# Up weights of two expert layers issued by SyncE, next to the slot rows, in place of ScalarE

**Profile.** How to read it: one execution, slowest core, us unless ns; L and a number is a source line. 1 busy time by engine, 2 the same in 40 slices (tenths; PEclk the granted TensorE clock), 3 DMA queues, 4 the chain that set the end, 5 groups by cost and what they waited for, 6 DMA issues and landing times. The chain is left out here.

```text
span 474.5 us, 7879 instructions
## 1 busy us (share of the span) xinstructions
PE 326.1 (69%) x1751; PEld 235.9 (50%) x1752; DVE 285.9 (60%) x1028; ACT 187.6 (40%) x397; POOL 203.7 (43%) x313
## 2 busy tenths in 40 slices
PE   3666999999654887776720499999840088888910
PEld 2544555565343676565620245444440088888910
DVE  1999785247778467767778880007778134444507
ACT  3779374154321056767762412212420123333400
POOL 2022020100777846777852430000577536766830
PEclk9989899999955578989975589999955579999965
DMA  8697440320114444555405046000173656766635
GB/s 290 262 370 272 167 178 0 111 68 1 46 51 118 102 126 134 155 145 143 121 17 176 0 161 194 0 1 0 38 223 107 168 154 214 228 223 221 202 94 188
DMA packets 50591, 64.91 MB, mean 137 GB/s; under 512 B 7332, under 2 KB 38481, under 8 KB 48512
## 3 DMA queue, kind: packets, MB, share of 16 engines
q1 hardware_dynamic: 33728, 39.57, 26.9%
q10 hardware_dynamic: 12096, 16.52, 10.6%
q0 software_dynamic: 4736, 8.47, 5.7%
HBM read 41.89 MB, written 12.94 MB: 116 GB/s over the span
## 5 line engine op out<-in xcount | busy, mean ns | idle before, releaser
L1187 PE MATMUL bank<-adjT,xagg 128*128 128x512 f32 x256 | 122.5, 607 | 2.3 <-DVE xagg L843 2.0
L505 POOL DMA_INDIRECT dispatched<-xmoe,pos x64 | 63.8, 997 | 101.9 <-DVE pos L932 83.6
L532 POOL DMA_INDIRECT expert_out<-slot_out,dest x84 | 85.6, 1019 | 19.2 <-issue 9.9
L1187 PEld LDWEIGHTS bank<-adjT,xagg 128*128 128x128 f32 x256 | 45.5, 194 | 39.7 <-issue 39.3
L1200 PE MATMUL bank<-ident,region 128*128 128x128 f32 x256 | 39.9, 303 | 20.3 <-DVE adjT L860 9.9
L1200 PEld LDWEIGHTS bank<-ident,region 128*128 128x128 f32 x256 | 34.1, 157 | 38.0 <-issue 28.2
L1321 PE MATMUL bank<-slotT,adjT 128*128 128x128 f32 x336 | 46.1, 282 | 0.0
L1310 PE MATMUL bank<-region,hbuf 128*128 x168 | 30.8, 309 | 18.5 <-ACT hbuf L726 14.6
L1321 PEld LDWEIGHTS bank<-slotT,adjT 128*128 128x128 f32 x336 | 42.6, 199 | 0.0
L1329 PE MATMUL bank<-ident,slot_in 128*128 128x128 f32 x84 | 24.4, 293 | 25.8 <-DMA slot_in<-dispatched 22.8
L1159 DVE TENSOR_TENSOR hbuf<-adjT,bank 128x256 f32<-128x256 f32 x42 | 17.7, 421 | 38.9 <-ACT adjT L783 36.9
(11 more groups left out here) (167 smaller groups left out, 484.8 us busy)
## 6 DMA issues: line engine op xcount, KB each, us to landing
region<-in_adj_dram SPq DMA_DIRECT2D x16, 1024.0 KB, 6.4
adjT<-region ACTq DMA_DIRECT2D x42, 256.0 KB
slot_in<-dispatched SPq DMA_DIRECT2D x84, 65.0 KB
region<-in_L_ffn_w_dram ACTq DMA_DIRECT2D x42, 128.0 KB, 2.1
region<-in_L_ffn_w_dram SPq DMA_DIRECT2D x2, 2048.0 KB, 11.1
dispatched<-fill_rows SPq DMA_DIRECT2D x32, 65.0 KB, 3.5
region<-expert_out SPq DMA_DIRECT2D x4, 512.0 KB, 5.6
adjT<-expert_out SPq DMA_DIRECT2D x4, 512.0 KB, 5.6
```

The lines of the kernel that those rows point to most:

```text
L505: G.indirect_dma_start(out=dispatched, out_offset=bass.IndirectOffsetOnAxis(ap=pos[:, k, t:t + 1], axis=0), in_=xmoe[:, t, :], in_offset=N ...
L532: G.indirect_dma_start(out=expert_out, out_offset=bass.IndirectOffsetOnAxis(ap=dest[:, h:h + 1], axis=0), in_=slot_out[:, h, :], in_offset ...
L1187: return [lambda j=j: T.matmul(bank[g][:], xagg[:, j, :], adjT[:, j, g * GW:(g + 1) * GW], start=(j == first), stop=(j == last)) for j in ...
```

**Starting point.**

| | before |
|---|---|
| time, median of 3 runs (us) | 476.1 |
| span of the profiled execution (us) | 474.5 |
| PE busy (us, share) | 326.1 (69%) |
| DVE busy | 285.9 (60%) |
| POOL busy | 203.7 (43%) |
| ACT busy | 187.6 (40%) |
| SyncE's DMA queue q1: packets, MB, share of 16 engines | 33728, 39.57, 26.9% |
| ScalarE's DMA queue q10: packets, MB, share | 12096, 16.52, 10.6% |

**Computes.**

```python
def _L0_ffn_ref(x, gate_w, gate_b, w1, b1, w2, b2, gamma, beta):   # K = 2 of E = 16, H = 128, F = 256
    topk_vals, topk_idx = jax.lax.top_k(x @ gate_w + gate_b, K)
    topk_w = jax.nn.softmax(topk_vals, axis=-1)
    h = jax.nn.relu(jnp.einsum('bsh,ehf->bsef', x, w1) + b1)
    expert_out = jnp.einsum('bsef,efh->bseh', h, w2) + b2
    ...                      # weighted sum of the two chosen experts, residual, layer norm

def _L1_ffn_ref(x, gate_w, gate_b, w1, w2, w3):
    ...                      # softmax gate, two experts of 16
    hidden = jax.nn.silu(jnp.einsum('bsd,edh->bseh', x, w1)) * jnp.einsum('bsd,edh->bseh', x, w2)
    expert_out = jnp.einsum('bseh,eho->bseo', hidden, w3)

x = x + _L0_gnn_ref(_layernorm(x), adj, L0_gnn_w)
x = x + _L0_ffn_ref(_layernorm(x), ...)
x = x + _L1_gnn_ref(_layernorm(x), adj, adj, ...)
x = x + _L1_ffn_ref(_layernorm(x), ...)
```

**Modification.** SyncE's step fetches row block s and then, from the third step on, the up weights of slot s-2, into the same ring and signalled on the same semaphores as before. At the head of 8 slots it loads 8 rows and 8 experts. ScalarE issues no up weights in either layer; it loads 8 experts where it loaded 12 in the first layer, and none in the second. The two early fetches that ScalarE made ahead of its first step are gone. SyncE now also waits for the second layer's weights to be in SBUF ahead of its slots.

```diff
@@ SyncE
+            up_rows = [L0_ffn_w1.rearrange("e d f -> d e f"), w12_1.rearrange("p e w f -> p e (w f)")]
...
+                def fetch(s):
+                    return list(zip(window(slot_row, ENG.SP, s, 0, UNROLL, E * RUN - P),
+                                    window(slot_expert, ENG.SP, s, -UP, UNROLL - UP, E - 1)))
+
                 def step(s, lo, hi, i, h, rows):
                     if live(lo, hi, 0):
                         if lo >= RING:
                             sp.wait_ge(row_turned[l], s - RING + 1)
                             sp.wait_ge(early_ready[l], s - RING + 1)
                         sp.dma_start(slot_in[:, h, :],
-                                     dispatched[bass.ds(rows[0], P), :]).then_inc(row_in[l][h], 16)
+                                     dispatched[bass.ds(rows[0][0], P), :]).then_inc(row_in[l][h], 16)
+                    if live(lo, hi, UP):
+                        ri, rh = rounds(i, h, UP)
+                        if lo - UP >= RING:
+                            sp.wait_ge(up_done[l], s - UP - RING + 1)
+                        sp.dma_start(up_w[l][:, rh:rh + 1, :],
+                                     up_rows[l][:, bass.ds(rows[0][1], 1), :]).then_inc(up_w_in[l][rh], 16)
...
                 sp.wait_ge(filled[l], 16 * E)
                 sp.wait_ge(scattered[l], 16 * K * NT)
-                run_slots(sp, step, 0, lambda s: window(slot_row, ENG.SP, s, 0, UNROLL, E * RUN - P))
+                if l == 1:
+                    sp.wait_ge(all_up_w_in, 16 * 2)
+                run_slots(sp, step, UP, fetch)
@@ ScalarE
-            def up_weights(l, i, h, expert):
...
-            def first_up_weights(l):
...
-                if live(lo, hi, -UP):
-                    up_weights(0, *rounds(i, h, -UP), experts[RING])
...
-            first_up_weights(0)
-            run_slots(act, step0, DOWN, lambda s: window(slot_expert, ENG.Activation, s, -UP, UNROLL + UP, E - 1))
+            run_slots(act, step0, DOWN, lambda s: window(slot_expert, ENG.Activation, s, -UP, UNROLL - UP, E - 1))
...
-                if live(lo, hi, -UP):
-                    up_weights(1, *rounds(i, h, -UP), experts[0])
...
-            act.wait_ge(all_up_w_in, 16 * 2)
...
-            first_up_weights(1)
-            run_slots(act, step1, DOWN, lambda s: window(slot_expert, ENG.Activation, s, UP, UNROLL + UP, E - 1))
+            run_slots(act, step1, DOWN)
```

More of the change, by code:

```diff
@@ L432, in one_more @@
                     sp.dma_start(slot_in[:, 0, :], dispatched[bass.ds(row, P), :]).then_inc(x_row_in, 16)
-                    w = L0_ffn_w1.rearrange("e d f -> d e f") if l == 0 else w12_1.rearrange("p e w f -> p e (w f)")
-                    sp.dma_start(up_w[l][:, 0:1, :], w[:, bass.ds(expert, 1), :]).then_inc(x_up_w_in, 16)
+                    sp.dma_start(up_w[l][:, 0:1, :], up_rows[l][:, bass.ds(expert, 1), :]).then_inc(x_up_w_in, 16)
                 beyond_main(sp, more, one_more)
@@ L700, in _ @@
                 nc.scalar.copy(wide[0:E, g % 2, :], bank[4 + g % 2][0:E, :]).then_inc(gatesT_ready, 1)
-            def up_weights(l, i, h, expert):
-                w = L0_ffn_w1.rearrange("e d f -> d e f") if l == 0 else w12_1.rearrange("p e w f -> p e (w f)")
-                act.dma_start(up_w[l][:, h:h + 1, :], w[:, bass.ds(expert, 1), :]).then_inc(up_w_in[l][h], 16)
-            def first_up_weights(l):
-                first = window(slot_expert, ENG.Activation, 0, 0, UP, E - 1)
-                for s in range(UP):
-                    up_weights(l, 0, s, first[s])
             def row_to_send(s, lo, i, h):
```

**Outcome.** Run time went up by 1.7%.

The changed kernel took 484.1 us (median of 4 runs, 482.6 to 485.2) against 475.9 us for the kernel before in the same series: ratio 1.0172, 95% interval 1.0144 to 1.0201. It is 1.7% slower.

What follows compares the result with a forecast made beforehand. It took ScalarE to bound the first expert layer, and TensorE the second except for ScalarE's loads at heads. Starts +7 us, first layer's heads about -3, second's 0: +4 us, so 480 us, between 469 and 489.

Steps and rivals of the forecast that it cites:

- the two starts: Start of each expert layer: eight more SyncE loads about 2.5 us, first up weights queued up to 1 us; +7 us together.
- No gain and no loss at the second layer's heads: Second expert layer, head of each 8 slots: TensorE still starves, now for rows and up weights; 0 us change.
- TensorE's hole of about 2 us a head: Second layer's heads: TensorE should still starve about 2 us, as SyncE's loads outlast its lead.
- The burst of loads: SyncE at each head of 8 slots: loads for about 5 to 6 us, by the rate of ScalarE's loads.
- SyncE's lead: SyncE ahead of TensorE: four slots, 5.8 us, less some 2 us for a row to land.
- SyncE's work for a slot: SyncE's issues of 0.49 and 0.36 us each; with loads, its own work about 12.8 us per 8 slots.
- The first layer's heads give 3 us: First expert layer, ScalarE the bound: a third of its loads goes, at most 1 us a head, about -3 us.
- faster if SyncE's loads fit into its lead, near 468 us: Rival: all four 2 us holes of the second layer close, first layer keeps its gain; chance of faster 0.28.

**Why the prediction held in direction, and where its steps missed.**

**Main cause.** SyncE became the engine that the slots wait for, through one register load at the head of each 8 slots. That load of eight experts takes 1.77 us, because its window starts two entries off a multiple of four in the table. With SyncE loading no experts, and every transfer still in its one queue, the kernel took 466.2 us (0.981 of the kernel before); with it, 484.1 us (1.017). With a load of twelve experts that starts on a multiple of four, 0.79 us long, and nothing else changed, it took 473.1 us (0.997): that alone takes the loss away.

**The direction held by luck.** The forecast got its loss from the two starts. By the traces they cost 2.7 us, and what the first layer gained by the time of the second layer's last scatter is 3.15 us, so these two nearly cancel. The loss is the 9.3 us of the term that stood at 0.

**"No gain and no loss at the second layer's heads": the step that failed.** The forecast had 0 there; the stretch from first to last activation grew by 9.3 us, from 67.9 to 77.2. TensorE's hole of about 2 us a head came as said (2.05 us), but out of sizes that were wrong and made up for each other. The burst of loads was taken as 5 to 6 us, at the rate of ScalarE's, and is 2.3 us (0.54 + 1.77; 3.45 us from issue to issue with the loop's end). SyncE's lead was taken as that of the rows, 5.8 us less 2 for landing. But TensorE starves for up weights, and these SyncE sends 2.84 us ahead of their use (432.44 to 435.28, the last slot ahead of a head), of which 2.4 us, the median, go into landing. When ScalarE sent them it was 4.62 us, as these rows of the kernel before show (up weights and up product of slot 21):

```profile
412.98 0.49 ACTq L705 DMA_DIRECT2D adjT<-region  x1
...
417.60 1.06 PE L1321 MATMUL bank<-slotT,adjT 128*128 128x128 f32 x8
```

So TensorE bears a gap in SyncE's issues of about 1.4 us, and not of 3.8: a gap of 3.45 us left a hole of 2.05, the gap of 2.51 us with the shorter load one of 1.19, and the gap of 1.52 us without the load none. And SyncE's work for a slot was taken as 0.85 us, the two issues, but after a head its pairs of issues follow each other only every 1.23 to 1.36 us, against TensorE's 1.45 us a slot, so it takes several slots to win its lead back. What the 9.3 us are, by the times between activations in the changed kernel against the kernel before:

- an ordinary group: 14.23 against 13.59 us, +0.6;
- a fifth head at slot 40, which cost nothing before since ScalarE had no weights left to fetch there: +2.7 for its group;
- TensorE's granted clock, which in the kernel before stayed at 1.00 from 388 us to the last slot and now fell twice to half, each time behind holes in TensorE's work: about +1.6 each, by the activations that follow at 2.6 to 2.8 us in place of 1.45, and one more at 1.75 and 1.98;
- one activation 1.7 us late, where a transfer of up weights took 4.5 us to land in place of the median 2.4 (399.61 to 404.1, with the product from 404.24), and the issue behind it 1.74 us in place of 0.49; the profile names VectorE's copy as what TensorE waited for, but that was done at 403.32;
- the other groups and the first slots, the remaining 1.1 us.

The windows of the changed kernel that show the first fall (us, length, TensorE busy, granted clock, DMA share, GB/s):

```profile
408.00:409.00 1.00, 0.00 (x0) 1.00 0.92 320
409.00:410.00 1.00, 0.75 (x6) 1.00 0.77 275
410.00:411.00 1.00, 1.00 (x8) 0.64 0.62 179
411.00:412.00 1.00, 1.00 (x7) 0.50 1.00 306
412.00:413.00 1.00, 1.00 (x7) 0.50 0.71 259
```

A clock of 0.50 is the lower of TensorE's two levels, 1.2 GHz. TensorE had stood still around 403.5 and through 408 before. That this fall belongs to the holes is argued from the trace: the kernels without the expert load, with the loads in two halves and with the longer load, whose holes are shorter, ran at 1.00 from 380 us to their last slot, but no run changed the clock alone.

**"The two starts cost 7 us": the mechanism was right, the size was not.** In the second layer the start cost 2.7 us: 1.3 until TensorE's first slot and 1.4 until the first up product, which waits 1.08 us for weights that were once there early. In the first layer, in this trace, it cost nothing. SyncE's first row went out at 164.0 in place of 162.5, but TensorE turned it at 167.1 as before (167.3): TensorE was still in its bias products until about 164, and the idle 3.0 us behind them ended in "issue", in both kernels, and not in the row. That hangs on the clock of those bias products, 0.50 in both traces. With the change in the first layer alone, and with the loads in two halves, it rose to 1.00 in the midst of them; TensorE was done at 158.6 and 156.1, and then stood 6.77 and 5.93 us until the first row had landed. There a later start counts.

**"The first layer's heads give 3 us": the size came out, the place did not.** TensorE's first to last slot row took 66.4 us, against 66.7. The gain is behind them: ScalarE's hole of 2.38 us ahead of slot 40's activations, behind its longer load, is down to 1.56 us and ends with TensorE's product, and the last result rows go out at 242.5 in place of 244.7. Another 0.9 us comes between there and the second layer's last scatter and is not explained. The heads gave nothing because SyncE held the slots there too: with its load shortened to 0.79 us, those slots took 61.7 us. The change in the first layer alone took 471.2 us (0.991 of the kernel before).

**The rival, "faster if SyncE's loads fit into its lead, near 468 us",** described the kernel without the expert load, which took 466.2 us. In the change as made the loads, though less than half as long as forecast, didn't fit, as the lead was shorter still.

On the price of a load the Trainium skill, "Runtime: NRT & Kernel Launch", section "Instruction fetch mechanics", states about 200 ns for each register of a TENSOR_LOAD, in bulk too; by that figure, an estimate, eight would take 1.6 us. This case's trace, where the tables lie in SBUF, agrees where the window starts two entries off (1.77 us for eight), and differs where it starts on a multiple of four (0.54 us for eight rows, 0.79 us for twelve experts); the measurements decide.

**What to carry to other kernels.**

Before work moves to an engine that looks idle, add up its register loads and its issues with the gaps between them, per round of the loop, and compare the sum with the pace of the bound: neither counts as busy time, but SyncE went from waiting 29.4 us in 70 to waiting 6.8. Look at each register load on its own row; if two loads of as many values differ by a factor of three, the start of the window in its table is the first thing to change, and loading more values can be the faster load. Take the lead from the transfer that is needed first, from its issue to its use less its landing: here it was 2.84 less 2.4 us for the up weights, not the 5.8 less 2 of the rows. Cutting a load in two can make it longer: the two halves left gaps of 4.40 us together where the whole left 3.45.

**What was not expected of the hardware.**

- A register load's time depends on where its window starts in the SBUF table: 8 values 0.54 us and 12 values 0.79 us on a multiple of four entries of 4 bytes, 8 values 1.77 us and 4 values 0.98 us two entries off. On ScalarE 8 values two entries off took 1.94 us, and on TensorE 8 values on a multiple of four 0.60 us. Odd starts did not occur. Why the start matters is not shown.
- With rows and up weights on SyncE's queue, single issues took up to 1.74 us in the changed kernel, 1.37 us with the longer load, 1.21 us without the expert load, 0.78 us with the loads in two halves, where the longest issue of slot rows before was 0.36 us and of up weights 0.57 us. In the changed kernel's second layer it came once, right behind the transfer that landed late and held one activation up by 1.7 us. What makes an issue wait was not tried.
- Holes of about 2 us in TensorE's work did not always lower its granted clock: in the changed kernel it stayed at 1.00 behind those at 423 to 425 and 437 to 439 us, and fell to 0.50 behind those at 403 and 408 and behind the one at 451 to 453.
